# Loading w2 as eight neighbouring rows per partition in a cross-attention and top-1 expert kernel

### What does this kernel compute?

```python
x = x + xattn(layernorm(x), ctx)      # softmax(x @ ctx.T) @ ctx
x = x + ffn(layernorm(x), gate_w, w1, b1, w2, b2)

# ffn: D = 256, D_FF = 1024, 8 experts, the best one of each token
for e in range(8):
    h = gelu(x_flat @ w1[e] + b1[e])  # 256 -> 1024
    y = h @ w2[e] + b2[e]             # 1024 -> 256
    out += where(expert_idx == e, expert_w, 0)[:, None] * y
```

### What was edited?

w2's hidden rows are numbered (p c) in place of (c p): partition p holds rows 8p to 8p+7, and group f holds the rows f, f+8, f+16 and so on. The first layer must make the same groups, so its stationary operand is every eighth column of w1, starting at f. b1 is loaded in the same order, [128, 8 experts, 8], straight into the layout in which ScalarE reads it, and only b2's 16 rows are still turned.

```diff
+        w1_by_group = w1_sb.rearrange("p s c (q f) -> p s c f q", f=FC)
-        bias_rows = sb("bias_rows", [NE * (FC + DC), P])
+        b1_sb = sb("b1_sb", [P, NE, FC])
+        bias_rows = sb("bias_rows", [NE * DC, P])
...
-                sp.dma_start(w2_sb[:, slot], w2[e].rearrange("(c p) d -> p c d", p=P)).then_inc(loaded, 16)
+                sp.dma_start(w2_sb[:, slot], w2[e].rearrange("(p c) d -> p c d", p=P)).then_inc(loaded, 16)
...
-                    sp.dma_start(bias_rows[0:NE * FC, :], b1.rearrange("e (c p) -> (e c) p", p=P)
-                                 ).then_inc(bias_loaded, 16)
-                    sp.dma_start(bias_rows[NE * FC:NE * (FC + DC), :], b2.rearrange("e (c p) -> (e c) p", p=P)
+                    sp.dma_start(b1_sb[:], b1.rearrange("e (p c) -> p e c", p=P)).then_inc(b1_loaded, 16)
+                    sp.dma_start(bias_rows[:], b2.rearrange("e (c p) -> (e c) p", p=P)
                                  ).then_inc(bias_loaded, 16)
...
-            pe.transpose(biasT_ps, bias_rows[:], ident[0:NE * (FC + DC), 0:NE * (FC + DC)]).then_inc(bias_turned, 1)
+            pe.transpose(biasT_ps, bias_rows[:], ident[0:NE * DC, 0:NE * DC]).then_inc(bias_turned, 1)
...
-                            last = pe.matmul(hid_bank[k][:, at:at + n], w1_sb[:, slot, c, bass.ts(f, P)],
+                            last = pe.matmul(hid_bank[k][:, at:at + n], w1_by_group[:, slot, c, f, :],
...
+            b1_of = b1_sb.rearrange("p e c -> p (e c)")
+            sc.wait_ge(b1_loaded, 16)
...
-                                             bias=biasT[:, bass.ds(e * FC + f, 1)], scale=1.0)
+                                             bias=b1_of[:, bass.ds(e * FC + f, 1)], scale=1.0)
```

More of the change, by code:

```diff
@@ L62, in xattn_moe @@
         w2_sb = sb("w2_sb", [P, SLOTS, FC, D])
+        w1_by_group = w1_sb.rearrange("p s c (q f) -> p s c f q", f=FC)
         gate_sb = sb("gate_sb", [P, DC, NE])
-        bias_rows = sb("bias_rows", [NE * (FC + DC), P])
+        b1_sb = sb("b1_sb", [P, NE, FC])
+        bias_rows = sb("bias_rows", [NE * DC, P])
         b2_rows = sb("b2_rows", [P, NE, D])
-        biasT = sb("biasT", [P, NE * (FC + DC)])
+        biasT = sb("biasT", [P, NE * DC])
         ident = sb("ident", [P, P])
@@ L158, in xattn_moe @@
         filled_ps = route_bank[:, 3 * NE:4 * NE]
-        biasT_ps = pair[0][:, 0:NE * (FC + DC)]
+        biasT_ps = pair[0][:, 0:NE * DC]
         first_xsT_ps = (bank[3][:, 0:TILE], pair[0][:, COLS:COLS + TILE])
@@ L177, in xattn_moe @@
         ctx_loaded = [sem(f"ctx_loaded{b}") for b in range(B)]
-        gate_loaded, bias_loaded = sem("gate_loaded"), sem("bias_loaded")
+        gate_loaded, bias_loaded, b1_loaded = sem("gate_loaded"), sem("bias_loaded"), sem("b1_loaded")
         clear_made, table_clear = sem("clear_made"), sem("table_clear")
@@ L559, in _ @@
                 value(b)
-            pe.wait_ge(bias_loaded, 32)
+            pe.wait_ge(bias_loaded, 16)
             pe.wait_ge(ctxT_ready, 2 * B)
-            pe.transpose(biasT_ps, bias_rows[:], ident[0:NE * (FC + DC), 0:NE * (FC + DC)]).then_inc(bias_turned, 1)
+            pe.transpose(biasT_ps, bias_rows[:], ident[0:NE * DC, 0:NE * DC]).then_inc(bias_turned, 1)
             first_tile(0)
@@ L812, in y_back @@
                     sc.activation(yT_extra[:, c, EXTRA * j:EXTRA * (j + 1)], yT_bank[c][:, P:TILE], ACT.Identity,
-                                  bias=biasT[:, bass.ds(j * DC + NE * FC + c, 1)], scale=1.0).then_inc(yT_extra_ready, 1)
+                                  bias=biasT[:, bass.ds(j * DC + c, 1)], scale=1.0).then_inc(yT_extra_ready, 1)
             gelus(0, 0)
```

### What did one profiled run look like?

The page is one execution under the profiler, slowest core; times in us unless marked ns, Lnnn a source line. Parts: engine busy times, 40 slices in busy tenths (PEclk is TensorE's granted clock), DMA queues, the critical chain, the costliest instruction groups (busy, mean ns, idle before and its releaser), DMA issues.

```text
span 123.6 us, 2408 instructions
## 1 busy us (share of the span) xinstructions
PE 107.9 (87%) x716; PEld 94.3 (76%) x716; DVE 52.7 (43%) x242; ACT 51.8 (42%) x179; POOL 33.9 (27%) x74
## 2 busy tenths in 40 slices
PE   4999898999998788897599799999999999999600
PEld 4987585678665576796599589999999999998500
DVE  0534769799988969201581550401404012011200
ACT  4023693696566611471053442707115471165000
POOL 7620453266435565300000030030300303011260
PEclk9999999999999999999999999999999999999985
DMA  3899998999999999322799599999200100001110
GB/s 85 232 287 316 357 370 244 361 377 378 392 374 400 370 396 371 122 51 36 195 314 311 186 289 402 356 363 304 80 19 5 45 0 20 14 5 42 34 45 13
DMA packets 17781, 26.46 MB, mean 214 GB/s; under 512 B 1582, under 2 KB 14975, under 8 KB 17504
## 3 DMA queue, kind: packets, MB, share of 16 engines
q1 hardware_dynamic: 16672, 24.33, 59.3%
q0 software_dynamic: 816, 1.85, 4.2%
q10 hardware_dynamic: 272, 0.01, 0.1%
HBM read 23.14 MB, written 3.31 MB: 214 GB/s over the span
## 4 chain that ended last, share of the span: by engine, by line
PE 68%; DMA 8%; SPq 6%; issue 6%; DVE 3%; ACT 2%; POOL 2%; POOLq 0%; DVEq 0%; ACTq 0%
PE pair L604 15%; PE bank L647 8%; PE bank L501 8%; PE bank L627 6%; DMA b_rows<-in_L_ffn_b_dram 6%; PE pair L647 6%; PE pair L459 5%; PE bank L479 4%; PE pair L479 4%; SPq L275 4%; SPq L272 3%; DMA token_table<-tok,pos_i 2%; PE bank L491 2%; PE bank L530 2%; PE pair L536 2%
## 5 line engine op out<-in xcount | busy, mean ns | idle before, releaser
L604 PE MATMUL pair<-xsT,w_sb 128*128 128x128 f32 (+1 forms) x256 | 31.2, 280 | 0.6 <-DVE xsT L984 0.5
L604 PEld LDWEIGHTS pair<-xsT,w_sb 128*128 128x128 f32 x256 | 30.5, 191 | 1.1 <-issue 0.9
L800 ACT ACTIVATE actT<-pair,biasT 128x144 f32<-128x144 f32 x64 | 19.3, 385 | 24.8 <-PE pair L604 14.1
L394 POOL DMA_INDIRECT out_dram<-res,rows x8 | 7.8, 979 | 59.4 <-DVE res L1022 50.2
L1008 DVE COPY xsT<-bank 128x256 f32<-128x256 f32 x7 | 3.0, 424 | 25.0 <-PE bank L582 25.0
L627 PE MATMUL bank<-actT,w_sb 128*128 128x144 f32 x96 | 12.4, 286 | 0.0
L501 PE MATMUL bank<-ctx_sb,probsT 128*112 128x264 f32 x48 | 12.1, 388 | 0.0
L627 PEld LDWEIGHTS bank<-actT,w_sb 128*128 128x128 f32 x96 | 12.0, 190 | 0.0
L344 POOL DMA_INDIRECT token_table<-tok,pos_i x8 | 8.1, 1009 | 12.9 <-issue 10.4
L647 PE MATMUL bank<-w_sb,actT 128*128 128x256 f32 x48 | 10.9, 379 | 0.0
L730 ACT ACTIVATE ctxT<-pair 128x375 f32<-128x375 f32 x16 | 6.8, 480 | 8.1 <-PE pair L459 8.1
(11 more groups left out here) (148 smaller groups left out, 163.5 us busy)
## 6 DMA issues: line engine op xcount, KB each, us to landing
w_sb<-in_L_ffn_w_dram SPq DMA_DIRECT2D x16, 1024.0 KB, 10.2
ctx_sb<-in_ctx_dram SPq DMA_DIRECT2D x8, 256.0 KB, 5.4
token_table<-rows SPq DMA_DIRECT2D x8, 146.2 KB, 4.2
rows<-token_table SPq DMA_DIRECT2D x8, 130.0 KB, 2.7
ctx_sb<-in_ctx_dram SPq DMA_DIRECT2D x8, 128.0 KB, 5.9
b_rows<-in_L_ffn_b_dram SPq DMA_DIRECT2D x1, 1024.0 KB, 7.3
x_sb<-in_x_dram SPq DMA_DIRECT2D x1, 672.0 KB, 7.0
x_sb<-in_x_dram SPq DMA_DIRECT2D x1, 224.0 KB, 2.8
```

Of the source, the lines that this page charges most:

```text
L394: pool.indirect_dma_start(out=out_rows, in_=res[:, slot, :], in_offset=None, out_offset=bass.IndirectOffsetOnAxis(ap=rows[:, rows_of, TOKE ...
L604: last = pe.matmul(hid_bank[k][:, at:at + n], w1_sb[:, slot, c, bass.ts(f, P)], xsT[:, j % 2, c, 0:n], start=(c == 0), stop=(c == DC - 1))
L800: last = sc.activation(actT[:, j % 2, f, :], hid_bank[k][:, at:at + TILE], ACT.Gelu, bias=biasT[:, bass.ds(e * FC + f, 1)], scale=1.0)
```

### What were the times without the change?

| what | value |
|---|---|
| time, median of 3 runs | 125.77 us (125.47 to 127.01) |
| time of the profiled execution | 125.36 us |
| its span | 123.6 us |
| TensorE busy with matmuls (PE) | 107.9 us, 87% |
| TensorE busy with weight loads (PEld) | 94.3 us, 76% |
| VectorE, ScalarE, GpSimd busy | 52.7, 51.8, 33.9 us |
| loads of w1 and w2 (16 of 1,024 KB), issue to landing | 10.2 us median |

### Faster or slower?

Run time went up by 21.9%.

The changed kernel takes 153.55 us (153.29 to 154.38, 5 runs) against 125.77 us (125.47 to 127.01, 5 runs): a ratio of 1.219, with an interval of 1.214 to 1.225. It is 27.8 us slower, and the time lies above the forecast range.

What follows compares the result with a forecast made beforehand. TensorE was taken to bound the kernel from about 70 us. Slower first-layer loads add 17.1 us (tiles 3 to 7) and 10.3 (tiles 0 to 2), less 3.0 of waits: +24, taken as +21, so 147 us, range 125 to 151.

Steps and rivals of the forecast that it cites:

- TensorE bounds the stretch: From about 70 us on, the first layer runs back-to-back matmul groups on TensorE: 3.57 us a narrow tile, 3.92 a wide one.
- nothing hides a slower load: First layer: a weight load's 112 to 120 ns plus a fixed part equals the narrow matmuls' spacing, leaving no slack.
- no change: Whole kernel: time within 2% of before, chance 0.42, against 0.54 for slower and 0.04 for faster by over 2%.
- the larger w2 pieces and the shorter bias turn: w2 in 8 KB pieces instead of 1 KB, bias turn of 16 rows instead of 80: nothing, or some tenths of a microsecond.
- the 1,024 pieces of 32 bytes for b1: b1 load, first needed near 52 us and issued long before: no effect on the time.
- The price of the stride: First layer's weight loads, f32 columns 32 bytes apart: +24 us if the fetch halves, taken as +21.
- a halved fetch: First layer's weight loads pace at about 223 ns: narrow tiles +3.6 us, wide ones +3.2, +24 us in all.
- the 3.0 us of waits for a tile's rows: Tiles 0 to 2: waits of 2.1 and 0.9 us swallow 3.0 us of the 10.3 us added there.
- the step from +24 to +21: Whole kernel: +24 us lowered to +21, as a penalty somewhat below twofold was held as plausible.
- The way to the other side: First layer's loads: fetch may have a factor of about two to spare, hiding the stride; kernel ends at 125.6 us.

### Why the loss was foreseen and its size was not

**The main cause is the first layer's weight load, which takes every eighth f32 column of w1.** That load went from 191 to 335 ns, a matmul of the first layer then came every 235 to 239 ns instead of every 112 (narrow tile of 128 rows) or 122 ns (wide tile of 144), and 256 of them lie on the chain that ends last. (A matmul here is one of the 32 that the trace lists for the first layer of a tile.) With this read alone changed, and w2 and the biases loaded as before, the kernel took 153.0 us; the whole change took 153.55. With the new transfers kept and the columns put back, it took 126.4 us, against 125.65 for the kernel before in the same session.

**That TensorE bounds the stretch and that nothing hides a slower load** held. With columns 8 bytes apart the load took 5 ns longer and a narrow tile's matmuls came 6 ns later (3.76 us for 32 instead of 3.57), so there the load had no slack; a wide tile kept its 3.92 us. After the change, wide and narrow tiles take the same 7.5 to 7.6 us, which shows that the load alone sets the pace. The forecast still gave no change a chance of 0.42, so it leaned to the loss and did not settle it.

**That the larger w2 pieces and the shorter bias turn gain nothing, or some tenths of a microsecond,** held. DMA packets fell from 17,781 to 11,573 and the weights landed in 9.4 us rather than 10.2, but TensorE had waited for no weight, and the kernel with these parts alone had a ratio of 1.010 (0.996 to 1.025), which leaves room for a gain of 0.4% at most. Whether the 1,024 pieces of 32 bytes for b1 cost a little is left open by that interval.

**The price of the stride is the step that failed.** The prediction put a halved fetch at 223 ns a matmul and +24 us in all, and then took +21 because a smaller penalty seemed as plausible. The spacing measured 235 to 239 ns: +3.9 to +4.1 us for a narrow tile where +3.6 was foreseen, +3.6 to +3.7 for a wide one where +3.2 was. The eight first layers grew by 31.4 us where the sum had 27.4, and the 3.0 us of waits for a tile's rows (2.1 and 0.9 us) were swallowed as forecast, so the median rose by 27.8 us, 2.6 us above the top of the range. Both errors point the same way: 4.0 us from a price of a column that was set too low, and some 3 us from the step from +24 to +21, which had no row behind it. No row and no run shows a fetch that halves; the 223 ns was the author's estimate from the 112 ns of the earlier trace rows and the 0.9 ns a column of the earlier trace rows. In its place the runs show a narrow tile's matmuls every 230 ns with columns 16 bytes apart and every 235 to 239 ns at 32.

**The way to the other side fell.** It held that an ordinary load might read slowly enough to hide the stride, since the turns of a tile's input (transposes on TensorE) load the same 128 columns in 141 ns. The load of neighbouring columns (191 ns) had room for columns 8 bytes apart (196 ns) and for no more: at 12 bytes it was at 262 ns, at 16 at 329 ns and the kernel at 152.7 us. Why the turns load in 141 ns, no run asked.

**What the price goes by.** Loads of 128 f32 columns took 191 ns for neighbours, 196 at 8 bytes, 262 at 12, 329 at 16, 326 at 28 and 335 at 32. That fits a price, by estimate, of about 1.1 ns (138 ns / 128) for each column that is the only one taken from its 16 bytes. It fits as well a fetch of the 16-byte pieces that runs beside the columns at about 2.1 ns a piece and shows only beyond 64 pieces; the runs do not tell the two apart. Under either, the load took 196 ns where each piece gives two columns and 329 where it gives one. The 16 bytes are a part of both readings that fits the distances run, and nothing else here shows them.

### What carries over to other kernels?

When a layout is changed to make a transfer tidier, follow the new stride to every engine that reads the tile, and above all to the stationary operand of a matmul with few streamed rows: here matmuls of 128 rows, 112 ns apart, just covered a load of neighbouring columns (5 ns more in the load set them 6 ns further apart), so what was added to the load came out at the end. Ask first whether anyone waits for the transfer; here no wait on weights stood in TensorE's list, so there was nothing to win. f32 columns 8 bytes apart cost little in these loads (126.2 us against 125.2), 12 bytes apart gave 137 us, and 16 bytes or more 151 to 153 us; 8, 12, 16 and 28 bytes are one run each.

### What did the runs show that was not expected?

The price does not grow smoothly with the distance: 196 ns at 8 bytes, 262 at 12, 329 at 16, and then it stays, 326 at 28 and 335 at 32. The step at 12 bytes is half of the full one (71 of 138 ns), which an even price added for each new 16-byte piece would not give: such a price would also have shown at 8 bytes, where 64 pieces are touched instead of 32, and there the load rose by 5 ns.

The load of lone columns (each the only one taken from its 16 bytes) did not slow down with TensorE's clock (331 ns on average at a granted clock of 0.50, 328 at 1.00). With every seventh column, TensorE waited 0.5 us for a tile's input, and soon after, from 51 to 53.5 us, the granted clock was 0.50; from 54 to 58 us it was 1.00. The first layer's loads in these two stretches:

```profile
L604 PEld LDWEIGHTS pair<-xsT,w_sb 128*128 128x128 f32 x12 | 2.9, 331 | 0.0
L604 PEld LDWEIGHTS pair<-xsT,w_sb 128*128 128x128 f32 x18 | 4.3, 328 | 0.0
```

Loads of neighbouring columns did slow down (190 ns at full clock, 338 at 0.50). With the new transfers and the columns put back, TensorE waited 2.0 us for a tile's rows, and from 62.64 to 64.4 us the clock was 0.50; the second layer's loads were then

```profile
L629 PEld LDWEIGHTS bank<-actT,w_sb 128*128 128x128 f32 x7 | 1.8, 338 | 0.0
```

So in these stretches TensorE's clock did not set the pace of the strided load. This rests on one stretch in each of two profiles, and why the clock fell there stays open: other profiles hold the same waits without a fall.
